# A fused two-FFN-and-attention kernel on eight cores: new instruction sequences in all stages

**Profile.** The page is one execution under the profiler, slowest core; times in us unless marked ns, Lnnn a source line. Parts: engine busy times, 40 slices in busy tenths (PEclk is TensorE's granted clock), DMA queues, the critical chain, the costliest instruction groups (busy, mean ns, idle before and its releaser), DMA issues.

```text
span 62.0 us, 1707 instructions; the slowest of 8 cores (58.7 to 62.0 us)
## 1 busy us (share of the span) xinstructions
PE 51.8 (84%) x632; PEld 34.0 (55%) x632; DVE 42.2 (68%) x181; ACT 31.1 (50%) x89; POOL 17.1 (28%) x31
## 2 busy tenths in 40 slices
PE   4998959999799984969979889999999995847650
PEld 1326413453397743649646655765858682836530
DVE  0072830579977790488799449997986988888920
ACT  0083410333422596399599649689864164166000
POOL 5704210379803922600170000000020003905500
DMA  0666972000000000000000000000000000000011
GB/s 0 174 49 153 240 228 72 0 0 0 0 0 5 0 0 0 11 5 0 0 0 11 0 0 0 11 0 0 0 11 0 0 11 5 0 0 0 0 42 42
DMA packets 1880, 1.66 MB, mean 27 GB/s; under 512 B 336, under 2 KB 1616, under 8 KB 1872
## 3 DMA queue, kind: packets, MB, share of 16 engines
q1 hardware_dynamic: 1152, 0.95, 6.9%
q10 hardware_dynamic: 720, 0.60, 3.7%
HBM read 1.42 MB, written 0.13 MB: 25 GB/s over the span
## 4 chain that ended last, share of the span: by engine, by line
PE 47%; DVE 24%; DMA 12%; issue 6%; POOL 3%; ACT 2%; SPq 1%; DVEq 0%
DMA w<-in_w 12%; DVE a_sc L663 7%; PE psum L957 6%; PE psum L1070 6%; PE psum L1056 6%; PE psum L977 5%; PE psum L1129 3%; PE psum L971 2%; PE psum L1116 2%; DVE f_g L559 2%; POOL f_ww L471 2%; PE psum L1094 2%; PE psum L1177 2%; PE psum L1101 2%; PE psum L1017 2%
## 5 line engine op out<-in xcount | busy, mean ns | idle before, releaser
L876 ACT ACTIVATE a_pr<-a_sc,a_mx 128x192 f32<-128x192 f32 x32 | 12.7, 446 | 3.2 <-DVE a_mx L663 3.2
L663 DVE CUSTOM_DVE_ANT_0 a_sc<-psum,bands 128x192 f32<-128x192 f32 x32 | 9.5, 353 | 4.6 <-PE psum L1056 4.5
L407 POOL TENSOR_TENSOR n_rstd<-n_ve,mhalf 128x1 f32<-128x1 f32 x6 | 3.5, 576 | 22.6 <-DVE n_ve L491 22.6
L1070 PE MATMUL psum<-ident,a_pr 128*128 128x128 f32 x48 | 6.8, 277 | 0.1
L1056 PE MATMUL psum<-k,qm 32*64 32x192 f32 x128 | 4.7, 345 | 2.3 <-ACT k L836 1.2
L983 PE MATMUL psum<-const-bfloat16-1.0 128*128 128x512 bf16 x12 | 5.5, 628 | 0.8 <-PEq L1293 0.8
L1070 PEld LDWEIGHTS psum<-ident,a_pr 128*128 128x128 f32 x48 | 5.3, 143 | 1.0 <-ACT a_pr L876 0.6
L957 PE MATMUL psum<-w,f_xnT 128*128 128x512 f32 x6 | 4.8, 929 | 0.7 <-DMA w<-in_w 0.7
L416 POOL TENSOR_TENSOR f_uu<-f_u,f_sc 128x512 f32<-128x512 f32 x3 | 3.8, 1280 | 4.8 <-DVE f_u L549 4.8
L471 POOL TENSOR_TENSOR f_ww<-f_ab,f_sqT 128x256 f32<-128x256 f32 x4 | 3.0, 766 | 7.8 <-DVE f_ab L736 5.5
L826 ACT ACTIVATE f_th<-f_u 128x512 f32<-128x512 f32 x3 | 1.9, 630 | 6.1 <-DVE f_u L549 6.1
(11 more groups left out here) (109 smaller groups left out, 104.2 us busy)
## 6 DMA issues: line engine op xcount, KB each, us to landing
w<-in_w ACTq DMA_DIRECT2D x1, 259.5 KB, 7.9
w<-in_w ACTq DMA_DIRECT2D x2, 128.0 KB, 4.3
w<-in_w SPq DMA_DIRECT2D x2, 128.0 KB, 7.5
w<-in_w SPq DMA_DIRECT2D x1, 256.0 KB, 8.2
x<-in_x SPq DMA_DIRECT2D x1, 128.0 KB, 2.7
out<-x SPq DMA_DIRECT2D x2, 64.0 KB, 1.6
bands<-in_bands SPq DMA_DIRECT2D x1, 96.0 KB, 8.1
x<-in_x SPq DMA_DIRECT2D x1, 64.0 KB, 2.7
```

The costliest lines, as they stand in the source:

```text
L663: nc.vector.tensor_tensor_reduce(out=a.sc[:, pair, at], in0=a.score[i][:, 0:KEYS], in1=m.bands[:, head // H, :], scale=-HD ** -0.5, scalar ...
L876: nc.scalar.activation(a.pr[:, pair, e * KEYS:(e + 1) * KEYS], a.sc[:, pair, e * KEYS:(e + 1) * KEYS], ACT.Exp, bias=a.mx[:, head:head + 1 ...
L1070: last = nc.tensor.transpose(a.pT_ps[pair % 2][:, n * P:(n + 1) * P], a.pr[:, pair, n * P:(n + 1) * P], m.ident)
```

**Timings so far.**

- time, median of 3 runs: 64.01 us (63.73 to 64.12)
- the profiled execution's own time: 63.74 us
- its span, core 0, the slowest: 62.0 us
- spans of cores 1 to 7: 59.1, 58.9, 58.7, 60.5, 59.2, 59.0, 61.3 us
- PE busy: 51.8 us, 84%
- DVE busy: 42.2 us, 68%
- ACT busy: 31.1 us, 50%
- POOL busy: 17.1 us, 28%
- chain that ended last: PE 47%, DVE 24%, DMA 12%, issue 6%, POOL 3%, ACT 2%

**Task.**

```python
def ffn(x):                       # 128 channels, 8 experts, top 2, hidden 64
    scores = softmax(x @ gate_w)
    scale = scatter(top_k(scores, 2))            # 0 for the six others
    xs = scale.T[:, :, None] * x[None]
    h = silu(einsum('etd,edh->eth', xs, w1)) * einsum('etd,edh->eth', xs, w3)
    return einsum('eth,ehd->etd', h, w2).sum(0)

def attention(x):                 # 16 heads of 8, key within 64 tokens of the query
    q, k, v = split(x @ in_proj_w.T + in_proj_b)
    p = softmax(where(|i - j| > 64, -inf, q k / sqrt(8)))
    return (p @ v) @ out_w.T + out_b

x = x + 0.5 * ffn(layernorm(x))
x = x + attention(layernorm(x))
x = x + 0.5 * ffn(layernorm(x))
```

**Patch.** In the first FFN: the logits of the two own tiles are computed 128 columns wide (the gate's 8 columns, the iota and zeros), with one idle matmul before and one after; the shift of the logits is a subtraction on VectorE, and the exponential waits for it and for rstd; the HALO gate's comparison moves from GpSimd to VectorE; GpSimd's second scaling of OUTER waits for INNER's g, and that of HALO for the normalised INNER tile; HALO's w3 product comes before INNER's down product. In attention: the scores' semaphores are counted by head; the neighbours' h, its transposes, and the neighbours' keys and values have other places; the centring of w1 and w3 is spread among the projections. In the second FFN: tile 0's wide steps are two halves each, two small steps of the gate move from VectorE to GpSimd, GpSimd's rstd of tile 1 comes after the first half of tile 0's product, x2 of tile 1 is added earlier, and two idle matmuls stand before the last down product.

```diff
...
 EPS = 1e-5
-IDLE_START, IDLE_LOAD = 9, 3
+IDLE_START, IDLE_GATE, IDLE_LOAD, IDLE_END = 9, 1, 3, 2
...
-    m.small = sb("small", [C, 2 * E])
+    m.small = sb("small", [C, P])
     m.gate, m.iota = m.small[:, 0:E], m.small[:, E:2 * E]
...
+    m.pad_set = sem("pad_set")
     m.in_x = sem("in_x")
...
     f1.logits = [bank[i][:, 0:E] for i in (4, 5, 7)]
+    f1.logits_wide = [bank[i][:, 0:P] for i in (4, 5)]
     f1.a = [bank[i] for i in (0, 1, 6)]
     f1.b = [bank[i] for i in (2, 3, 7)]
-    f1.hT_ps = [[bank[i][:, 0:2 * P] for i in pair] for pair in ((0, 1), (2, 3), (6, 7))]
+    f1.hT_ps = [[bank[i][:, 0:2 * P] for i in pair] for pair in ((0, 1), (2, 3), (4, 7))]
     f1.y_ps = [bank[i][:, 0:C] for i in (4, 5, 6)]
...
     j.v_ps = [bank[5][:, 0:6 * BLOCK], bank[7][:, P:P + 4 * BLOCK]]
-    m.idle_ps = [bank[7], bank[3], bank[2]]
+    m.idle_ps = [bank[7], bank[3], bank[2], bank[0]]
...
     a.ot_ps = [bank[i][:, 0:2 * P] for i in (6, 6, 6, 3)]
-    a.ox = bank[7][:, 0:2 * P]
+    a.ox = [bank[i][:, 0:2 * P] for i in (7, 7, 7, 4)]
     a.oT_ps = bank[7][:, 0:P]
...
-    m.w1c_ps, m.w3c_ps = bank[2], bank[3]
+    m.w1c_ps, m.w3c_ps = bank[2], bank[6]
     m.gatec_ps = bank[6][:, 0:E]
...
     f2.logits = [bank[i][:, 0:E] for i in (1, 5)]
-    f2.a = [[bank[2][:, LOWER], bank[2][:, UPPER]], [bank[3][:, LOWER], bank[2][:, UPPER]]]
-    f2.b = [[bank[6][:, LOWER], bank[6][:, UPPER]], [bank[7][:, LOWER], bank[1][:, UPPER]]]
-    f2.a_whole, f2.b_whole = bank[2], bank[6]
+    f2.a = [[bank[2][:, LOWER], bank[5][:, UPPER]], [bank[3][:, LOWER], bank[2][:, UPPER]]]
+    f2.b = [[bank[3][:, LOWER], bank[6][:, UPPER]], [bank[7][:, LOWER], bank[1][:, UPPER]]]
     f2.scT = [bank[i][:, 0:P] for i in (0, 4)]
...
     def marked(n, f, t):
-        pool.wait_ge(f.s_topi, t + 1)
-        for i in range(2):
-            nc.gpsimd.tensor_scalar(f.each[:, t, i, :], m.iota, f.topi[:, t, i:i + 1], None, ALU.is_equal
-                                    ).then_inc(f.s_each[t], 1)
-        pool.wait_ge(f.s_each[t], 2)
+        pool.wait_ge(f.s_each[t], 1)
         nc.gpsimd.tensor_tensor(f.both[:, t, :], f.each[:, t, 0, :], f.each[:, t, 1, :], ALU.add
...
         pool.wait_ge(f.s_both, 2)
-        nc.gpsimd.tensor_scalar(f.hot[:, t, :], f.both[:, t, :], n.rstd[:, t, :], None, ALU.mult
+        nc.gpsimd.tensor_tensor(f.hot[:, t, :], f.both[:, t, :], n.rstd[:, t, :].broadcast_to([P, E]), ALU.mult
                                 ).then_inc(f.s_hot[t], 1)
...
     scaled_twice(f1, INNER)
+    marked(n1, f1, HALO)
+    pool.wait_ge(f1.s_g, INNER + 1)
     scaled_twice(f1, OUTER)
-    marked(n1, f1, HALO)
     rstd(n2, INNER)
+    pool.wait_ge(n2.s_xn, INNER + 1)
     scaled_twice(f1, HALO)
...
-    def weighted(f, t):
-        for i, half in enumerate((LOWER, UPPER)):
-            pool.wait_ge(f.s_ab, 2 * t + i + 1)
-            if i == 0:
-                pool.wait_ge(f.s_sqT, t + 1)
-            nc.gpsimd.tensor_tensor(f.ww[:, t, half].rearrange("p (n q) -> p n q", q=P),
-                                    f.ab[:, t, half].rearrange("p (n q) -> p n q", q=P),
-                                    f.sqT[:, t, :].unsqueeze(1).broadcast_to([P, 2, P]), ALU.mult).then_inc(f.s_ww, 1)
+    def gate_weights(f, t):
+        pool.wait_ge(f.s_each, t + 1)
+        nc.gpsimd.tensor_tensor(f.both[:, t, :], f.each[:, t, 0, :], f.each[:, t, 1, :], ALU.add).then_inc(f.s_both, 1)
+        pool.wait_ge(f.s_both, t + 1)
+        pool.wait_ge(n3.s_rstd, t + 1)
+        nc.gpsimd.tensor_tensor(f.hot[:, t, :], f.both[:, t, :], n3.rstd[:, t, :].broadcast_to([P, E]), ALU.mult
+                                ).then_inc(f.s_hot, 1)
+    def weighted_half(f, t, i):
+        half = (LOWER, UPPER)[i]
+        pool.wait_ge(f.s_sqT, t + 1)
+        pool.wait_ge(f.s_ab, 2 * t + i + 1)
+        nc.gpsimd.tensor_tensor(f.ww[:, t, half].rearrange("p (n q) -> p n q", q=P),
+                                f.ab[:, t, half].rearrange("p (n q) -> p n q", q=P),
+                                f.sqT[:, t, :].unsqueeze(1).broadcast_to([P, 2, P]), ALU.mult
+                                ).then_inc(f.s_ww[t][i], 1)
     rstd(n3, 0)
-    weighted(f2, 0)
+    gate_weights(f2, 0)
+    weighted_half(f2, 0, 0)
     rstd(n3, 1)
-    weighted(f2, 1)
+    gate_weights(f2, 1)
+    weighted_half(f2, 0, 1)
+    weighted_half(f2, 1, 0)
+    weighted_half(f2, 1, 1)
...
-    def shift(n, f, t):
+    def lowered(f, t):
         dve.wait_ge(f.s_top, t + 1)
-        dve.wait_ge(n.s_rstd, t + 1)
-        nc.vector.tensor_scalar(f.nmax[:, t, :], f.top[:, t, 0:1], n.rstd[:, t, :], -1.0, ALU.mult, ALU.mult
-                                ).then_inc(f.s_nmax, 1)
+        nc.vector.tensor_scalar(f.lowered[:, t, :], f.logits[t], f.top[:, t, 0:1], None, ALU.subtract
+                                ).then_inc(f.s_lowered, 1)
...
+    def placed(f, t):
+        dve.wait_ge(f.s_topi, t + 1)
+        nc.vector.tensor_tensor(f.each[:, t], m.iota.unsqueeze(1).broadcast_to([P, 2, E]),
+                                f.topi[:, t, 0:2].unsqueeze(2).broadcast_to([P, 2, E]), ALU.is_equal
+                                ).then_inc(f.s_each[t], 1)
     def quotient(f, t):
...
     def own_variances(n):
...
         nc.vector.tensor_scalar(n.ve[:, own, :], n.mv[:, own, 1:2], EPS, None, ALU.add).then_inc(n.s_ve, OWN_TILES)
-    def own_shifts(n, f):
-        dve.wait_ge(f.s_top, OWN_TILES)
-        dve.wait_ge(n.s_rstd, OWN_TILES)
-        nc.vector.scalar_tensor_tensor(f.nmax[:, own, :], f.top[:, own, 0:1], -1.0, n.rstd[:, own, :],
-                                       ALU.mult, ALU.mult).then_inc(f.s_nmax, OWN_TILES)
...
         dve.wait_ge(f.s_both, 1)
+        dve.wait_ge(n.s_rstd, OWN_TILES)
         nc.vector.tensor_tensor(f.hot[:, own, :], f.both[:, own, :], n.rstd[:, own, :].broadcast_to([P, OWN_TILES, E]),
...
+    nc.vector.memset(m.small[:, 2 * E:], 0.0).then_inc(m.pad_set, 1)
     dve.wait_ge(m.in_x, 16)
...
     largest(f1, INNER)
+    lowered(f1, INNER)
     centred(n1, m.x0, HALO)
     largest(f1, OUTER)
-    own_shifts(n1, f1)
+    lowered(f1, OUTER)
     places(f1, INNER)
...
     largest(f1, HALO)
-    shift(n1, f1, HALO)
+    lowered(f1, HALO)
     places(f1, HALO)
+    placed(f1, HALO)
     added(f1, INNER)
...
     quotient(f1, HALO)
+    scales(f1, HALO, HALO)
     added(f1, OUTER)
     hidden_from(f1, OUTER)
-    scales(f1, HALO, HALO)
     second_stats(INNER)
...
     second_stats(OUTER)
+    normalised(n2, m.x1, OUTER)
     added(f1, HALO)
-    normalised(n2, m.x1, OUTER)
...
     def extremes(quad):
-        dve.wait_ge(a.s_score, quad + 1)
         for i in range(QUAD):
             head = QUAD * quad + i
+            dve.wait_ge(a.s_score, head + 1)
             pair, at = head // 2, slice(i % 2 * KEYS, (i % 2 + 1) * KEYS)
...
     def outputs(u):
         t, c = u * UNIT // H, u * UNIT % H * HD
-        by_head = a.ox.rearrange("p (h c) -> p h c", c=32)
+        by_head = a.ox[u].rearrange("p (h c) -> p h c", c=32)
         dve.wait_ge(a.s_ox, u + 1)
...
-    def third_stats(t):
+    def added_x2(t):
         dve.wait_ge(a.s_pj, t + 1)
...
         nc.vector.tensor_tensor(m.x2[:, t, :], a.pj, m.x1b[:, t, :], ALU.add).then_inc(a.s_x2, 1)
+    def third_stats(t):
         dve.wait_ge(a.s_x2, t + 1)
...
     def best(f, t):
         largest(f, t)
+        lowered(f, t)
         places(f, t)
-        shift(n3, f, t)
     def gate_places(f, t):
...
                                 ).then_inc(f.s_each, 1)
-        dve.wait_ge(f.s_each, t + 1)
-        nc.vector.tensor_tensor(f.both[:, t, :], f.each[:, t, 0, :], f.each[:, t, 1, :], ALU.add).then_inc(f.s_both, 1)
-        dve.wait_ge(f.s_both, t + 1)
-        dve.wait_ge(n3.s_rstd, t + 1)
-        nc.vector.tensor_scalar(f.hot[:, t, :], f.both[:, t, :], n3.rstd[:, t, :], None, ALU.mult).then_inc(f.s_hot, 1)
...
     def for_chunks(ap, n):
...
-    def gated_whole(f, t):
-        dve.wait_ge(f.s_a_sb, 2 * t + 2)
-        dve.wait_ge(f.s_scT, t + 1)
-        nc.vector.tensor_tensor(chunks_of(f.u[:, t, :]), for_chunks(f.scT[t], NCH), chunks_of(f.a_sb[:, t, :]),
-                                ALU.mult).then_inc(f.s_u[t], 2)
-    def up_product_whole(f, t):
-        dve.wait_ge(f.s_a_sb, 2 * t + 2)
-        dve.wait_ge(f.s_b, 2 * t + 2)
-        nc.vector.tensor_tensor(f.ab[:, t, :], f.b_whole, f.a_sb[:, t, :], ALU.mult).then_inc(f.s_ab, 2)
     def gated_half(f, t, i):
...
     def turned_half(f, t, i):
...
         dve.wait_ge(f.s_th[t], i + 1)
-        dve.wait_ge(f.s_ww, 2 * t + i + 1)
+        dve.wait_ge(f.s_ww[t][i], 1)
         nc.vector.scalar_tensor_tensor(f.hT[:, t, 2 * i:2 * i + 2, :].rearrange("p n q -> p (n q)"), f.th[:, t, half],
...
+    hidden_from(f1, HALO)
     dve.wait_ge(m.in_bands, 16)
...
         extremes(quad)
-        if quad == 0:
-            hidden_from(f1, HALO)
         if quad == 2:
...
         if quad == 7:
-            third_stats(0)
+            added_x2(0)
+    pair_transposed(14)
+    third_stats(0)
```

(152 more changed lines are left out.)

**Forecast.** The prediction took core 0 as bound by TensorE's lower clock until about 13.4 us, then by a chain alternating between TensorE and VectorE; five gains summed to 2.7 us, from 64.0 to 61.3 us, range 59.9 to 63.6.

**Effect.** The kernel now needs 7.7% less time.

| | before | after |
|---|---|---|
| time, median | 63.87 us (62.94 to 64.12) | 58.51 us (58.45 to 59.74) |
| ratio | | 0.9235, interval 0.9098 to 0.9372 |
| the pair again, with the experiments | 62.65 us | 58.58 us, ratio 0.9432 (0.9347 to 0.9518) |
| profiled execution: span of the slowest core | 62.0 us | 56.8 us |
| its cores' median span | 59.1 us | 56.6 us |

The medians are of all executions; the ratios and their intervals leave out the slow ones, where one execution was over 1.5% above the fastest of its kernel or the cores of one die were behind the other's, so 58.58 over 62.65 us is 0.935 and the ratio beside it is 0.9432.

A forecast was written before the change was run, and what follows sets the result against it.

The forecast's parts named there:

- The sum: Forecast gains on the slowest core, core 0, added up: 1.1 + 0.4 + 0.4 + 0.3 + 0.5 = 2.7 us.
- If core 0 gets the clock of core 3, the 1.8 us go; about 60%, so 1.1.: First up products: padded logits and two idle matmuls fill TensorE at 5 to 7 us; 1.1 us expected.
- The first g takes 1.43 us beside GpSimd and 0.67 without, half of it counted: First FFN, inner tile: holding GpSimd until the first g saves up to 0.8 us; half counted, as outer g waits.
- HALO's w3 product into the gap, 0.4 us.: First FFN: the neighbours' 0.86 us w3 product moves into a 0.5 us gap before the first down product, saving 0.4.
- Scores per head give about 0.3 us.: Attention: VectorE begins before all four heads are done; little gain where TensorE is full, about 0.3 us.
- The last FFN's product and the rstd behind it: 0.7 less 0.2.: Last FFN: splitting GpSimd's 1.41 us product, rstd after one half, saves 0.7 us; VectorE waits may return 0.2.

The follow-up runs named there:

- the pair again, with the experiments: The kernel before and the whole change, unaltered, measured once more on the chip of the follow-up runs: 58.58 us against 62.65, ratio 0.9432.

**Why the prediction was wrong.**

The forecast was 61.3 us, 59.9 to 63.6, and 58.5 us were measured: the direction was right, the size, 2.7 us, half of the 5.4. Two steps failed. The sum weighed one core by a chance and left out how the time is made, as the slowest of eight; and in the last FFN it priced the wrong stretch. Two further terms came near their stretch by luck.

Main cause of the gain: two things of like size. The time is that of the slowest of eight cores, and before, the slowest lagged 1.0 to 3.6 us behind the median of its execution in 13 of 14 executions; with the change the lag was 0.2 to 0.55 us in seven of eight. And the sequences themselves shortened every core, by the median 59.0 to 56.5 us.

- *If core 0 gets the clock of core 3, the 1.8 us go; about 60%, so 1.1.* Mechanism right, undersized. On core 0 the up products took 1,057 ns at the median before, TensorE's lower level, and 592 after, the higher, and the stretch from the first up product to the first g fell by 1.50 us. Core 4, whose weights were in time, shows the level by itself: its span before was 60.5 us, 1.35 above the median of its execution. Without the wide logits and idle matmuls the changed kernel took 60.68 us at the median of four and 59.29 at the least, instead of 58.5, although its median core was 0.2 us shorter. Count a core as left behind when it is 1.2 us or more above the third shortest of its execution. Over all kernels that were run that holds for 10 of 224 cores with the wide logits and idle matmuls and for 49 of 144 without; in the executions that the ratios use it is 6 of 192 and 22 of 72. A mean granted clock under 0.98 stands for none of the 224 and 13 of the 144, all left behind. The forecast gave one core a chance, where the slowest of eight sets the time: as three of eight were at the low level in the one trace, one nearly always is.
- *Not in the sum: the weights' landing.* Core 0's first up product began at 9.00 us before, 7.80 after, 1.2 us of the 5.3. It came at 8.5 to 9.05 us on one core in four other traces, with and without parts of the change. Nothing shows that the change brings the weights sooner; when both kernels were timed again the gain was 4.1 us, and the 1.3 us that are missing are about this much, which does not show that they are it. What decides the landing is open. It is also a second reason for a core to be left behind: with the wide logits and idle matmuls alone in the kernel before, one core was late by its weights with up products of 592 ns at the median, the high level.
- *The first g takes 1.43 us beside GpSimd and 0.67 without, half of it counted* and *HALO's w3 product into the gap, 0.4 us.* Together 0.8 were forecast for the path to the normalised INNER tile, and 0.73 were measured, but not in these shares. The whole of the shorter g arrived: ScalarE's copy of INNER's transposed h came 1.68 us after the first g's start and not 2.50. The w3 product did not fit into its gap: the down product (L977, then L981) began 0.99 us after that copy and not 0.53, which takes 0.46 us back. From there to the normalised tile it took 2.77 us and not 3.14. What the w3 product's new place is worth in all was not tried. Before and then after, core 0, timelines:

```profile
13.90 1.50 DVE L559 SCALAR_TENSOR_TENSOR f_g<-f_th,f_uu 128x512 f32<-128x512 f32 x1
16.40 0.71 ACT L831 ACTIVATE f_hT<-psum 128x256 f32<-128x256 f32 x2 [1.87 <-PE psum L971]
16.93 1.13 PE L977 MATMUL psum<-w,f_hT 128*128 128x128 f32 x8 [0.24 <-ACT f_hT L831]
```

```profile
11.20 0.69 DVE L575 SCALAR_TENSOR_TENSOR f_g<-f_th,f_uu 128x512 f32<-128x512 f32 x1
12.88 0.71 ACT L834 ACTIVATE f_hT<-psum 128x256 f32<-128x256 f32 x2 [1.35 <-PE psum L975]
13.01 1.02 PE L966 MATMUL psum<-w,f_xnT 128*128 128x512 f32 x2
13.87 1.05 PE L981 MATMUL psum<-w,f_hT 128*128 128x128 f32 x8
```

- *The second hold on GpSimd was missed.* With both holds undone and GpSimd's order of before, the changed kernel took 60.19 us: they are worth 1.6 us in it. The normalised tile takes 0.34 us alone and 1.37 when GpSimd's 1.27 us product starts with it. Before, it slipped in 0.16 us ahead; the wide logits and idle matmuls alone shifted that and made the kernel before 1% slower (62.97 against 62.35 us) on cores that all had the high clock in the trace; with this hold added the median core fell from 60.05 to 59.0 us.
- *Scores per head give about 0.3 us.* The stretch from the first scores to the transpose of x2 fell by 0.29 us, and 0.67 us came back with the counting by quad restored (59.54 us for the whole), so the counting is worth more than forecast and the other moves in this stage cost some of it. That the stretch agreed is luck.
- *The last FFN's product and the rstd behind it: 0.7 less 0.2.* Wrong step. The stretch in which they lie did not move, 7.45 and 7.47 us. Counted from the transpose, rstd of tile 1 starts 0.24 us and VectorE's scales 0.36 us sooner, but the scales then stand beside GpSimd's product. After, core 0, timeline:

```profile
49.45 0.73 POOL L477 TENSOR_TENSOR f_ww<-f_ab,f_sqT 128x256 f32<-128x256 f32 x1
49.59 0.73 DVE L727 SCALAR_TENSOR_TENSOR f_sc<-f_ex,f_rsum,f_hot 128x128 f32<-128x128 f32 x1 [0.26 <-POOL f_hot L470]
```

  They took 0.35 us before, so their end did not move. What gained was the stretch ahead, from the transpose of x2 of tile 0 to that of tile 1, 6.99 to 5.74 us. As the traces read, most of it is the order: the transposes and values of the attention's last quad now stand ahead of tile 0's first up products, and VectorE copies the first of them ahead of tile 0's gate. Counted from tile 0's transpose, the last values end at 2.49 us and not 3.42, and the projection of tile 1 (L1125, then L1136) starts at 4.91 us and not 5.92. The shorter wait of x2 behind VectorE's wide steps gave about 0.25 us. Before and then after, core 0, timelines (tile 0's transpose, last values, projection, x2 of tile 1):

```profile
45.32 0.33 PE L1169 MATMUL psum<-ident,x 128*128 128x128 f32 x1
48.33 0.41 PE L1101 MATMUL psum<-a_pT,v 64*9 64x64 f32 x16
51.24 0.49 PE L1125 MATMUL psum<-w,a_oT 128*128 128x128 f32 x2
51.98 0.28 DVE L689 TENSOR_TENSOR x<-psum,x1b 128x128 f32<-128x128 f32 x1
```

```profile
41.25 0.27 PE L1186 MATMUL psum<-ident,x 128*128 128x128 f32 x1
43.33 0.41 PE L1110 MATMUL psum<-a_pT,v 64*9 64x64 f32 x16
46.16 0.44 PE L1136 MATMUL psum<-w,a_oT 128*128 128x128 f32 x2
46.64 0.29 DVE L703 TENSOR_TENSOR x<-psum,x1b 128x128 f32<-128x128 f32 x1
```

  With the whole stage put back the kernel took 59.42 us, 0.8 to 0.9 more than the change's 58.51 and 58.58; its moves were not undone one by one.
- *Not in the sum: the projections*, 2.57 to 2.17 us from the normalised OUTER tile to the first scores. ScalarE's copy of the centred w3 (0.59 us) now comes behind the copy of q and not ahead of it. That this gave the 0.4 us is read from the traces and was not tried by itself.

**What to carry to other kernels.**

With one launch over many cores, read the spread of the cores first: what one core in eight suffers by chance, the time pays nearly always. Filler work that cost the median core 0.2 us was worth 0.8 us here against the fastest of four executions without it and 2.2 us against their median. A sequence change shifts which instructions of VectorE and GpSimd start together, so each hold and each filler should be judged with the other in place: alone, the filler here lost 1%. Ask of each stage which step of which tile the next tile's chain waits behind; here the last quad of the attention, which stood behind the other tile's gate and first product, was worth more, as the traces read, than the queue that the profile's chain named. And compare a forecast stretch by stretch: two terms that agreed in sum did not agree in their parts.

**What the runs showed of the hardware.**

- Some VectorE steps with GpSimd's product beside them last until that product has ended, however small they are: a comparison of 16 columns took 1.15 us and not 0.17, scales 0.70 and not 0.23 (8 columns) and 0.73 and not 0.35 (128 columns), the first g 1.50 to 1.66 and not 0.69, a normalised tile 1.38 and not 0.34, the last one even though its start is shown 0.02 to 0.03 us ahead of GpSimd's. Products with one operand in PSUM (0.69 us, 128x512) took the same in both cases. The Trainium skill, page "SBUF — State Buffer", section "Who interferes with whom", calls the port pair that VectorE and GpSimd share an exclusive lock, held for a whole instruction, which VectorE needs with two inputs in SBUF or in a two-port mode; these traces agree.
- The lower level of TensorE's clock need not stand in the column of the granted clock: it read 1.00 on core 0 over the stretch where 512 columns took 1,057 ns instead of 592, and 0.50 on core 7 of the same trace.
- After the same work on every core, the level differed between the cores of one execution: three of eight were low.
- Waiting with TensorE idle did not always end in the low level: one core of the changed kernel without the wide logits stood idle for 1.61 us before its first up product and did it at the high level (592 ns at the median), while core 7 before had waited 1.28 us and did it at the low level.
